# Resequenced exit of the small-head attention and token-first opening of the second attention

## The diff under test

It has five parts. At the exit of the small-head attention the second turn to columns and the turn to rows each stand one `result` earlier, and `result(2, 3)` goes behind `result(3, 1)`. With `LOW_FIRST`, at the end of the small-head attention and of the second gated FFN, the low parts of tiles 0 and 1 stand ahead of the statistics of tile 2. In the 6-bit linear stage on all tiles, the residual and statistics of tile 0 stand ahead of the low parts of tiles 2 and 3. In the second attention ScalarE and GpSimd take six weight pieces instead of eight ahead of the copies of the first two token tiles; pieces 6 and 7 follow those copies, and pieces 8 and 9 follow the load of the exponential's table. GpSimd takes the low parts of pieces 6 to 9 only when all four tiles are normalised, and those of pieces 10 and 11 only when the low part of the first rotated queries is there.

```diff
--- before.py
+++ after.py
@@ -84,7 +84,7 @@
 PIECES_AHEAD = [("k", 0), ("v", 0, 0), ("v", 0, 1), ("q", 0), ("q", 1), ("q", 2), ("q", 3), ("k", 1),
                 ("o", 0), ("o", 1), ("q", 4), ("q", 5), ("q", 6), ("q", 7)]
 
-PIECES_FIRST, PIECES_EARLY, PIECES_FREE = 3, 8, 10
+PIECES_FIRST, PIECES_EARLY, PIECES_LATER, PIECES_FREE = 3, 6, 8, 10
 
 
 def token_columns(tiles):
@@ -362,7 +362,7 @@
             self.nc.vector.tensor_scalar(self.n_xn[:, m, :], s.x[:, m, :], self.n_mv[:, m, 0:1],
                                          self.n_y[:, m:m + 1], ALU.subtract, ALU.mult).then_inc(s.norm.normed, 1)
 
-    def finish(self, dve, s, residual):
+    def finish(self, dve, s, residual, started=False):
 
 
         following, before = s.next, s.x_new_total - s.tiles_out
@@ -376,9 +376,10 @@
             self.statistics(following, t)
 
         first, second = self.halves(s.tiles_out) if s.SPACED else (range(s.tiles_out), ())
-        residual(first[0])
+        if not started:
+            residual(first[0])
         for t in first[1:]:
-            if s.APART:
+            if s.APART and (t > 1 or not started):
                 sums(t - 1)
             residual(t)
             if not s.APART:
@@ -388,10 +389,13 @@
         self.inverse_deviation(dve, following, first)
         self.normalise(dve, following, first)
         for t in second:
-            if t == second[-1]:
+            if t == second[-1] and not s.LOW_FIRST:
                 for m in first:
                     self.low_part(dve, following, m)
             residual(t)
+            if t == second[0] and s.LOW_FIRST:
+                for m in first:
+                    self.low_part(dve, following, m)
             sums(t)
         if second:
             self.aggregate(dve, following, second)
@@ -404,13 +408,17 @@
             self.ps[:, s.NORM_BANK + m, :].rearrange("p (c t) -> p c t", c=C),
             self.xh[:, :, P * m:P * m + P].bitcast(F32), ALU.subtract).then_inc(nm.lo, 1)
 
-    def norm_vector(self, dve, s):
+    def norm_vector(self, dve, s, between=None):
 
         todo = range(s.tiles)
         if s.prev.SPACED:
             todo = self.halves(s.tiles)[1]
             self.inverse_deviation(dve, s, todo)
             self.normalise(dve, s, todo)
+        if between is not None:
+            between(0)
+            dve.wait_ge(s.x_new, 1)
+            self.statistics(s.next, 0)
         for m in todo:
             self.low_part(dve, s, m)
 
@@ -488,6 +496,7 @@
     x_new_total = TB
     NORM_BANK = 4
     SPACED = APART = False
+    LOW_FIRST = True
     GATE_UP, DOWN = slice(0, 2 * C * P), slice(2 * C * P, FFN_M)
     dequant = None
 
@@ -792,6 +801,7 @@
     NORM_BANK = 0
     Y_BANK = 4
     SPACED = APART = True
+    LOW_FIRST = False
 
     def __init__(self, pr, tag, tiles, source=None):
         self.pr, self.nc, self.tiles, self.tiles_out = pr, pr.nc, tiles, tiles
@@ -851,7 +861,6 @@
 
     def vector(self, dve):
         nc, pr = self.nc, self.pr
-        pr.norm_vector(dve, self)
 
         def residual(m):
             dve.wait_ge(self.norm.biased, m + 1)
@@ -860,7 +869,12 @@
             return nc.vector.scalar_tensor_tensor(out=xm, in0=pr.ps[:, self.Y_BANK + m, :], scalar=0.5,
                                                   in1=xm, op0=ALU.mult, op1=ALU.add).then_inc(self.x_new, 1)
 
-        pr.finish(dve, self, residual)
+        if self.tiles < NT:
+            pr.norm_vector(dve, self)
+            pr.finish(dve, self, residual)
+            return
+        pr.norm_vector(dve, self, between=residual)
+        pr.finish(dve, self, residual, started=True)
 
     def scalar(self, act):
         self.pr.load_table(act, ACT.Sqrt)
@@ -915,7 +929,7 @@
 
 
     NORM_BANK = 0
-    SPACED, APART = True, False
+    SPACED, APART, LOW_FIRST = True, False, True
     tiles = NT
     tiles_out = NT
     Q_SCALE = HD0 ** -0.5
@@ -1190,13 +1204,12 @@
         self.outputs_to_columns(pe, 0)
         self.result(pe, 1, 1)
         self.values(pe, self.GROUPS_IN_ALL - 1)
-        for u, t in ((1, 2), (1, 3)):
-            self.result(pe, u, t)
+        self.result(pe, 1, 2)
         self.outputs_to_columns(pe, 1)
-        for u, t in ((2, 0), (2, 1)):
+        for u, t in ((1, 3), (2, 0)):
             self.result(pe, u, t)
         self.outputs_to_rows(pe)
-        for u, t in ((2, 2), (2, 3), (3, 0), (3, 1), (3, 2), (3, 3)):
+        for u, t in ((2, 1), (2, 2), (3, 0), (3, 1), (2, 3), (3, 2), (3, 3)):
             self.result(pe, u, t)
         pr.keep_warm(pe, self.next.NORM_BANK, pr.WARM_SPLIT)
         pr.norm_tensor(pe, self.next, pr.halves(NT)[0])
@@ -1634,7 +1647,7 @@
 
 
     NORM_BANK = 0
-    SPACED, APART = False, True
+    SPACED, APART, LOW_FIRST = False, True, False
     S1, S0, TA, TC, O, W, Y = 0, 1, 2, 3, 4, 5, 6
 
     AHEAD_BANKS = (O, W, Y, Y + 1, W, O)
@@ -2045,10 +2058,12 @@
         nc, pr = self.nc, self.pr
         first, second = pr.halves(NT)
         pr.norm_scalar(act, self, first)
-        for piece in PIECES_AHEAD[PIECES_EARLY:PIECES_FREE]:
+        for piece in PIECES_AHEAD[PIECES_EARLY:PIECES_LATER]:
             self.split_hi(act, piece, nc.scalar.copy, self.w_hi_act)
         pr.deviations(act, self, second)
         pr.load_table(act, ACT.Exp)
+        for piece in PIECES_AHEAD[PIECES_LATER:PIECES_FREE]:
+            self.split_hi(act, piece, nc.scalar.copy, self.w_hi_act)
         pr.norm_scalar(act, self, second)
         self.fetch(act, ("v", 0, 0))
         self.fetch(act, ("k", 0))
@@ -2105,7 +2120,11 @@
 
     def gpsimd(self, pool):
         ops = self.nc.gpsimd
-        for piece in PIECES_AHEAD[PIECES_EARLY:PIECES_FREE + 2]:
+        pool.wait_ge(self.norm.normed, NT)
+        for piece in PIECES_AHEAD[PIECES_EARLY:PIECES_FREE]:
+            self.split_lo(pool, piece)
+        pool.wait_ge(self.t_lo, self.rotations.index(("q", 0)) + 1)
+        for piece in PIECES_AHEAD[PIECES_FREE:PIECES_FREE + 2]:
             self.split_lo(pool, piece)
         self.rotate(pool, ops, ("q", 1))
         self.rotated_lo(pool, ops, ("q", 1))
```

## The computation

```python
x = L0_attn_x                                      # (4, 512, 512) float32
x = x + 0.5 * _L0_ffn_ref(_layernorm(x), ...)      # gate, up, silu, down
x = x + _L0_attn_ref(_layernorm(x), ...)           # 32 heads of 16, causal softmax, wo
x = x + 0.5 * _L0_ffn_ref(_layernorm(x), ...)
x = x + 0.5 * _L1_ffn_ref(_layernorm(x), ...)      # weights unpacked from 6 bits
x = x + _L1_attn_ref(_layernorm(x), ...)           # rotary positions, 32 heads of 128, wo
x = x + 0.5 * _L1_ffn_ref(_layernorm(x), ...)
return x
```

## Where the time went without the edit

| what | value |
|---|---|
| time, median of 3 runs | 621.85 us (621.05 to 621.93) |
| the profiled execution's own time | 618.12 us |
| its span, slowest core (core 5) | 616.3 us, granted clock 0.947 |
| span of core 0 | 606.6 us, granted clock 0.986 |
| TensorE busy | 584.9 us, 95% of the span |
| VectorE, ScalarE, GpSimd busy | 357.3, 317.1, 333.6 us |
| chain that ended last | PE 77%, DVE 12%, ACT 3%, DMA 3%, POOL 2% |

### Profiler output for the unedited kernel

How to read it: one execution, slowest core, us unless ns; L and a number is a source line. 1 busy time by engine, 2 the same in 40 slices (tenths; PEclk the granted TensorE clock), 3 DMA queues, 4 the chain that set the end, 5 groups by cost and what they waited for, 6 DMA issues and landing times.

```text
span 616.3 us, 9605 instructions; the slowest of 8 cores (604.3 to 616.3 us)
## 1 busy us (share of the span) xinstructions
PE 584.9 (95%) x3489; PEld 485.4 (79%) x3489; DVE 357.3 (58%) x862; ACT 317.1 (51%) x667; POOL 333.6 (54%) x253
## 2 busy tenths in 40 slices
PE   7999999899999999899999979899999999999986
PEld 6888887877666666898888769779899989989765
DVE  5343004468677604432232677888687878777854
ACT  4533333235565652433332254877777777776540
POOL 2998565110033440458764282597697769657311
PEclk9999999988888888789999999999999999999999
DMA  8833201353553211733220084233343333332000
GB/s 237 253 103 103 53 0 40 75 83 75 89 94 68 50 32 53 199 96 104 98 51 2 21 249 107 69 98 110 86 104 104 85 104 103 90 99 53 1 0 35
DMA packets 29182, 53.53 MB, mean 87 GB/s; under 512 B 9040, under 2 KB 9936, under 8 KB 29008
## 3 DMA queue, kind: packets, MB, share of 16 engines
q1 hardware_dynamic: 28752, 52.33, 32.9%
q10 hardware_dynamic: 384, 0.59, 0.8%
HBM read 44.65 MB, written 0.52 MB: 73 GB/s over the span
## 4 chain that ended last, share of the span: by engine, by line
PE 77%; DVE 12%; ACT 3%; DMA 3%; POOL 2%; issue 1%; SPq 1%; DVEq 0%; ACTq 0%
PE ps L586 20%; PE ps L601 10%; PE ps L1761 6%; PE ps L1857 6%; PE ps L1792 5%; PE ps L1832 5%; PE ps L1150 4%; PE ps L1131 3%; PE ps L1748 3%; PE ps L1775 3%; PE ps L1100 3%; DVE ps L1271 2%; PE ps L1804 2%; PE ps L1032 2%; PE ps L1067 2%; DVE n_st L317 1%
## 5 line engine op out<-in xcount | busy, mean ns | idle before, releaser
L720 DVE SCALAR_TENSOR_TENSOR f_h<-ps,f_bias,f_silu 128x512 f32<-128x512 f32 (+1 forms) x24 | 16.8, 706 | 115.2 <-ACT f_silu L695 115.2
L586 PE MATMUL ps<-xh,f_hi 128*128 128x512 f32 (+1 forms) x208 | 77.2, 371 | 3.4 <-DVE xl L402 1.9
L586 PE MATMUL ps<-xh,f_lo 128*128 128x512 f32 (+1 forms) x208 | 76.6, 368 | 0.0
L586 PE MATMUL ps<-xl,f_hi 128*128 128x512 f32 (+1 forms) x208 | 76.6, 368 | 0.0
L744 POOL TENSOR_TENSOR f_lo<-f_raw,f_hi 128x1024 fp32r<-128x1024 f32 x22 | 53.9, 2448 | 36.5 <-ACT f_hi L656 36.3
L1271 DVE CUSTOM_DVE_ANT_0 ps<-ps,a_causal 128x512 f32<-128x512 f32 (+3 forms) x128 | 58.6, 521 | 4.2 <-PE ps L1100 4.0
L1727 POOL TENSOR_TENSOR r_al<-r_raw,r_ah 128x512 fp32r<-128x512 f32 x40 | 52.4, 1327 | 13.8 <-ACT r_ah L1721 12.0
L1355 ACT ACTIVATE a_p<-ps 128x512 f32<-128x512 f32 (+1 forms) x96 | 44.1, 525 | 22.5 <-PE ps L1135 22.3
L1907 DVE TENSOR_SCALAR r_p<-r_p,r_inv 128x512 f32<-128x512 f32 x64 | 54.6, 894 | 1.1
L771 POOL TENSOR_TENSOR f_hl<-f_h,f_hh 128x512 fp32r<-128x512 f32 (+1 forms) x24 | 29.9, 1249 | 44.7 <-ACT f_hh L700 44.6
L695 ACT ACTIVATE f_silu<-ps,f_bias 128x512 f32<-128x512 f32 (+1 forms) x24 | 15.4, 652 | 73.3 <-PE ps L586 73.3
(11 more groups left out here) (191 smaller groups left out, 1721.0 us busy)
## 6 DMA issues: line engine op xcount, KB each, us to landing
r_raw<-in_at_w SPq DMA_DIRECT2D x80, 256.0 KB, 2.8
f_raw<-in_ffn_w SPq DMA_DIRECT2D x18, 769.0 KB, 5.2
a_raw<-in_at_w SPq DMA_DIRECT2D x10, 256.0 KB, 4.8
a_q<-n_xn SPq DMA_DIRECT2D x12, 128.0 KB, 4.1
x<-in_x SPq DMA_DIRECT2D x4, 256.0 KB, 4.9
r_rope<-in_rope SPq DMA_DIRECT2D x1, 1024.0 KB, 9.4
a_k<-a_kh SPq DMA_DIRECT2D x14, 64.0 KB, 2.3
f_raw<-in_ffn_gu_last SPq DMA_DIRECT2D x2, 384.0 KB, 3.9
```

The costliest lines, as they stand in the source:

```text
L586: last = self.nc.tensor.matmul(pr.ps[:, bank, tok], w[buf][:, cols], x[:, c, tok], start=(c == 0 and a == 0), stop=(c == C - 1 and a == 2))
```

## Timing with the edit

The edit saved 1.0% of the run time.

The changed kernel takes 615.77 us (median of 4 runs) against 621.45 us before, 5.7 us less. The ratio on record is 0.9897, with an interval of 0.9867 to 0.9926, which is about 6.4 us (4.6 to 8.3). The forecast was 616.4 us with a range of 614.0 to 618.8.

What follows compares the result with a forecast made beforehand. The prediction took TensorE, where the change acts, to wait for token tiles passing through VectorE, ScalarE and GpSimd in fixed order. Terms 1.0 + 2.2 + 1.2 + 1.0 = 5.4 us gave 616.4 us, range 614.0 to 618.8.

Steps and rivals of the forecast that it cites:

- The sum: Whole kernel: 1.0 + 2.2 + 1.2 + 1.0 = 5.4 us saved, giving 616.4 us; chance of faster 0.90.
- Small-head exit: End of small-head attention: one result earlier gives 0.70 us, low parts ahead of tile 2's statistics 0.3 us; together 1.0 us.
- Second FFN's exit and linear stage: Second FFN's exit: the same swap also delays tiles 2 and 3, counted as nothing; the linear stage got no separate term.
- The wait of 2.66 us ahead of the first products: Second attention's opening: with pieces 6 and 7 behind the token copies, about 2.2 us of this wait goes.
- the 2.6 us of slow products: Second attention: two twelve-product blocks could return up to 2.6 us; 1.2 us counted, as the second tiles then bind.
- The hold: Second attention: GpSimd held back shortens VectorE's 1.78 us rotation; TensorE's 1.03 us wait before first scores goes, 1.0 us.
- The rival: Second and third heads: GpSimd's piled-up pieces delay rotations, losing all 5.4 us and 1.5 more, 623.4 us; slower 0.05.

## Afterwards

### Why the prediction was right on the time and wrong on the main cause

The main cause of the gain is that GpSimd is held back in the opening of the second attention, first until all four token tiles are normalised and then until the first queries are rotated, and, on top of that, ScalarE's new order, six weight pieces instead of eight ahead of the first token copies. From the first product of the linear stage to the first scores the kernel before takes 36.3 us (mean of eight cores). With ScalarE's new order alone it takes 36.9 us, with GpSimd's holds alone 33.8 us, and in the changed kernel, with both, 31.0 us. With everything changed but the hold until all tiles are normalised, it is back at 36.1 us.

- *The sum, 5.4 us and 616.4 us.* Measured 615.77 us, about 6.4 us less than before by the ratio (4.6 to 8.3). On core 0 the trace gives 0.9 us at the small-head exit, 0.2 us ahead of the linear stage and 5.3 us from there to the scores, 6.4 us together. That the two agree so closely is chance: the whole span of core 0 fell by 9.3 us (606.6 to 597.3), of which 1.5 us went in the second gated FFN, whose first products ran at the higher clock, and 1.2 us ahead of the first change.
- *Small-head exit, 1.0 us from turns one product earlier and low parts ahead of the statistics.* Right: with this part alone the stretch from the end of the last value products to the first gate product falls from 13.88 to 13.00 us, 0.9 us.
- *Second FFN's exit and linear stage, nothing.* Right in sum: with these parts undone, the stretch from the FFN's last product to the scores is 34.8 us (mean of eight cores), as with them. They bring 0.2 us and lose 0.3 us, as two small VectorE operations then take 0.88 and 1.15 us beside GpSimd's pieces.
- *The wait of 2.66 us ahead of the first products goes, 2.2 us, by ScalarE's order.* The wait did fall, to 0.35 us, and by this order alone: the first products come 2.97 or 2.98 us after the first token tiles' turn on every core of every kernel with it. But as a gain of the order the step is wrong. Alone, it moves the wait: TensorE then waits 3.97 us (core 4) one step later for the second token tiles, and the stretch is 0.6 us longer than before.
- *Of the 2.6 us of slow products 1.2 us come back, since the table load and two pieces stand ahead of the second tiles' copies.* This is the step that failed. It named the wrong thing as binding the second tiles. With ScalarE's table load and pieces ahead of their copies TensorE waits no more than 0.32 us for the second tiles' low parts in the changed kernel. What binds them, unless GpSimd is held, is VectorE: a copy of the mask and three operations of the norm, 0.15 to 0.16 us each in the changed kernel, take 1.07 to 1.25 us each beside GpSimd's pieces. With GpSimd held, the first products to the second half take 6.22 us instead of 8.33, 2.1 us for this term in place of 1.2.
- *The hold is worth 1.0 us, at the rotation.* Its second half is: without the hold of the later pieces the rotation takes 1.78 instead of 0.69 us, and the stretch 1.2 us more. The first half, which holds GpSimd until all tiles are normalised, was priced at nothing, though the trace of before had two such operations at 1.20 and 1.25 us; it is worth about 5 us in the changed kernel (36.1 us without it, 31.0 with it).
- *The rival, a pile of weight pieces on GpSimd that delays the second and third heads.* It did not come: from the first scores to the next value projection 20.00 us pass before and 19.91 us after on core 0.

The kernel before showed the failed step ahead of any run. On two of its cores, 2 and 3, the first twelve products already took 1.65 and 1.64 us, and not 2.93 as on core 0; TensorE then waited 3.40 and 3.44 us for the second tiles, and the stretch from the linear stage to the scores was 36.5 and 37.7 us, no shorter than the mean of 36.3. Timeline of core 3 with three operations of the norm beside GpSimd's pieces and the wait, then of core 0 with the copy of the mask and one operation of the norm:

```profile
354.58 1.26 DVE L334 TENSOR_SCALAR n_v<-n_mv 128x2 f32<-128x2 f32 x1
...
355.95 1.11 DVE L340 SCALAR_TENSOR_TENSOR n_t<-n_y 128x2 f32<-128x2 f32 x1
357.10 1.19 DVE L342 TENSOR_TENSOR n_t<-n_t,n_v 128x2 f32<-128x2 f32 x1
...
359.12 1.98 PE L452 MATMUL ps<-ident,n_xn 128*128 128x128 f32 x8 [3.44 <-DVE n_xn L362]
```

```profile
359.15 1.20 DVE L1953 COPY r_causal<-maskb 128x256 bf16<-128x256 bf16 x1
360.27 1.25 DVE L334 TENSOR_SCALAR n_v<-n_mv 128x2 f32<-128x2 f32 x1
```

So the time came out by two errors that met, which is luck: the 3.4 us forecast for the order (2.2 and 1.2) and the 1.0 us for the hold are about the size of the 5.3 us that the two give together. Alone the order loses 0.6 us and the holds gain 2.5 us, so most of it is given only when both are there.

Which engine ended the wait can be read from a pairing of lengths: the same small operation at 0.16 us with GpSimd still and at over 1 us with it busy. The Trainium skill, "SBUF — State Buffer", section "Who interferes with whom", says that VectorE and GpSimd share a port pair which one instruction holds whole, and that VectorE instructions with two SBUF inputs or in a two-port mode contend while others do not. The trace agrees: the product of two SBUF tiles (L342) takes 1.11 us beside GpSimd and 0.16 us without, and the low parts of the tokens, which read one PSUM and one SBUF operand, take 1.27 to 1.30 us for two either way.

### What to carry to other kernels

A chain of tiny VectorE operations on the critical path is priced by what GpSimd runs beside it, and not by its own length alone (4.6 us against 0.6 for four operations here): look for the same operation at two lengths in the trace before pricing a reorder. When an early wait is removed, follow the next tile through the same engines before booking the gain; a reorder and a hold can each look poor alone (here a loss of 0.6 us and a gain of 2.5 us) and pay together (5.3 us). Holding GpSimd back cost nothing behind the opening: from the first scores to the next value projection 19.91 us pass, before 20.00.

### What the runs showed of the hardware that was not expected

A stretched small operation of VectorE ends within 0.1 us of the end of one of GpSimd's instructions of about 1.3 us. With ScalarE's order alone, on core 4, the four end at 357.23, 358.40, 359.81 and 361.03 us, and GpSimd's instructions at 357.14, 358.38, 359.79 and 361.01. The four cost 4.6 us in place of 0.6 (1.07, 1.25, 1.11 and 1.18 us). Two others between them stay at 0.15 and 0.16 us; they start at 358.32 and 358.50 us, where one GpSimd instruction ends (358.38) and the next starts (358.53). The kernel before has only two stretched ones on core 0, as GpSimd's pieces end there at 361.50 us, with the second of them (361.52).

TensorE's clock after the small-head exit differs from core to core of one execution. Windows on two cores of the changed kernel just after the first gate product, then of the kernel before: window, its length, busy time and count of TensorE's products and weight loads, VectorE, ScalarE, GpSimd, granted clock, DMA share, GB/s.

```profile
239.00:241.50 2.50, 2.50 (x21) 2.50 (x22) 2.43 (x7) 0.49 (x2) 2.40 (x1) 1.00 0.26 54
```

```profile
240.90:243.40 2.50, 2.50 (x12) 2.50 (x13) 2.43 (x7) 0.46 (x2) 2.37 (x1) 0.53 0.00 0
```

```profile
241.00:243.50 2.50, 2.42 (x11) 2.45 (x12) 2.40 (x7) 0.97 (x2) 2.34 (x1) 0.50 0.00 0
```

Same program, same waits of TensorE just before (0.9 and 1.6 us on both), 1.00 on one core and 0.53 on the other: 2.4 GHz and close to 1.2. In the kernel before these waits are 1.6 and 1.8 us. Among cores whose mean clock is 0.98 or more, the stretch from the first gate product to the last down product took 94.1 to 94.2 us in 12 of 24 with the new exit, and 95.4 us or more in all 16 with the old one, so the new exit seems to save another 1.5 us on some cores. Among cores of a lower mean clock the first 36 gate products took 5.05 or 5.06 us, and not 6.18 or more, in 8 of 16 with the new exit and in 1 of 8 with the old one. Only these counts bear on how often; that the shorter wait is the reason is not shown.
